# Attention row sums by accumulating DMA, twelve split key tiles of sixteen in a ring of four, one copy of q

**Profile.** The page is one execution under the profiler, slowest core; times in us unless marked ns, Lnnn a source line. Parts: engine busy times, 40 slices in busy tenths (PEclk is TensorE's granted clock), DMA queues, the critical chain, the costliest instruction groups (busy, mean ns, idle before and its releaser), DMA issues. The chain is left out here.

```text
span 2693.8 us, 32626 instructions
## 1 busy us (share of the span) xinstructions
PE 2562.2 (95%) x10837; PEld 1849.5 (69%) x10837; DVE 2153.8 (80%) x3080; ACT 1669.6 (62%) x1914; POOL 2180.4 (81%) x1109
## 2 busy tenths in 40 slices
PE   7986999799999999999999999999999999996998
PEld 2333776677777777777777777776777777764877
DVE  5767676588888888888888888888888888887365
ACT  2234232477767777776777677767767777775165
POOL 2543899299989998998899899889989998997466
PEclk9998999999999999999999999999999999998999
DMA  2002565100000000000000000000000000003721
GB/s 72 0 0 67 162 175 172 34 13 5 9 19 3 13 5 17 5 10 5 17 13 1 21 5 9 5 17 5 9 21 1 13 5 9 1 5 68 250 71 56
DMA packets 122488, 93.73 MB, mean 35 GB/s; under 512 B 55423, under 2 KB 110962, under 8 KB 122067
## 3 DMA queue, kind: packets, MB, share of 16 engines
q1 hardware_dynamic: 119346, 84.43, 11.1%
q0 software_dynamic: 2976, 7.22, 0.8%
HBM read 64.95 MB, written 27.56 MB: 34 GB/s over the span
## 5 line engine op out<-in xcount | busy, mean ns | idle before, releaser
L1940 DVE TENSOR_TENSOR at_top<-at_psum_s,at_top 128x512 f32<-128x512 f32 x960 | 662.0, 690 | 190.1 <-ACT at_prob L1847 166.9
L1847 ACT ACTIVATE at_prob<-at_psum_s 128x1024 f32<-128x1024 f32 x512 | 521.4, 1018 | 347.4 <-PE at_psum_s L883 347.4
L2079 POOL TENSOR_TENSOR at_p_lo<-at_prob,at_p_hi 128x1024 fp32r<-128x1024 f32 x256 | 616.3, 2408 | 4.7 <-PE at_psum_o L883 3.5
L1853 ACT ACTIVATE at_prob<-at_prob 128x1024 f32<-128x1024 f32 x512 | 538.5, 1052 | 109.0 <-DVE at_prob L1929 107.7
L1929 DVE TENSOR_TENSOR at_prob<-at_prob,at_psum_m 128x1024 f32<-128x1024 f32 x512 | 604.0, 1211 | 0.0
L2108 POOL TENSOR_TENSOR at_acc<-at_acc,at_prob 128x1024 f32<-128x1024 f32 x189 | 453.3, 2398 | 82.7 <-ACT at_prob L1853 71.1
L1772 PE MATMUL at_psum_o<-at_prob,at_v 128*128 128x512 f32 x1024 | 483.1, 594 | 7.6 <-issue 3.7
L2112 POOL TENSOR_TENSOR at_acc<-at_acc,at_prob 128x1024 f32<-128x1024 f32 x189 | 454.8, 2406 | 0.0
L881 PE MATMUL at_psum_s<-at_q_hi,sw_gate_up_hi 128*128 128x512 f32 x1024 | 402.6, 393 | 5.4 <-DVE sw_gate_up_lo L1921 5.4
L882 PE MATMUL at_psum_s<-at_q_lo,sw_gate_up_hi 128*128 128x512 f32 x1024 | 401.5, 392 | 0.0
L883 PE MATMUL at_psum_s<-at_q_hi,sw_gate_up_lo 128*128 128x512 f32 x1024 | 400.3, 391 | 0.0
(11 more groups left out here) (348 smaller groups left out, 4602.9 us busy)
## 6 DMA issues: line engine op xcount, KB each, us to landing
ef_gate_up<-in_ef_gate_up SPq DMA_DIRECT2D x8, 1024.0 KB, 13.3
at_wq_split<-lf_pieces SPq DMA_DIRECT2D x8, 512.0 KB, 2.9
at_wk_split<-lf_pieces SPq DMA_DIRECT2D x8, 512.0 KB, 3.4
at_wv_split<-lf_pieces SPq DMA_DIRECT2D x8, 512.0 KB, 3.0
at_wo_split<-lf_pieces SPq DMA_DIRECT2D x8, 512.0 KB, 3.7
at_sum_rows<-at_group_sums SPq DMA_DIRECT2D x256, 2.0 KB, 1.5
ef_down<-in_ef_down SPq DMA_DIRECT2D x8, 512.0 KB, 12.6
ef_rows_in<-ef_zeros SPq DMA_DIRECT2D x23, 128.5 KB, 6.8
```

What stands on the lines that cost most here:

```text
L1847: nc.scalar.activation(pair(u, c, half), psum_s[:, 2 * half:2 * half + 2, :], ACT.Copy).then_inc(kept, 1)
L1853: nc.scalar.activation(part, part, ACT.Exp, scale=SCALE).then_inc(exp_done, 1)
L1940: nc.vector.tensor_tensor(top[:, u % 2, :], psum_s[:, t, :], top[:, u % 2, :], ALU.max).then_inc(maxed, 1)
L2079: nc.gpsimd.tensor_tensor(p_lo[:, at, :], part, p_hi[:, at, :].bitcast(F32), ALU.subtract).then_inc(p_lo_ready, 1)
```

**Starting point.**

- time, median of 3 runs: 2695.34 us (2694.63 to 2697.25)
- the profiled execution: 2695.6 us; its span 2693.8 us
- mean granted TensorE clock: 0.988
- TensorE busy: 2562.2 us, 95%
- VectorE busy: 2153.8 us, 80%
- ScalarE busy: 1669.6 us, 62%
- GpSimd busy: 2180.4 us, 81%
- moved by DMA: 93.73 MB, mean 35 GB/s

**Reference program.**

```python
q = _mxfp4_matmul(x, wq_codes, wq_scales) + bq        # k and v likewise
scores = jnp.einsum('bqhd,bkhd->bhqk', q, k) / jnp.sqrt(jnp.float32(HEAD_DIM))
attn = jax.nn.softmax(scores, axis=-1)
out = jnp.einsum('bhqk,bkhd->bqhd', attn, v).reshape(B, S, NUM_HEADS * HEAD_DIM)
return _mxfp4_matmul(out, wo_codes, wo_scales) + bo
```

**Modification.**

- Three tiles of each step are split instead of two (12 of 16 in a pass). Their parts lie in a ring of four slots; pieces of one or two tiles are made, and a slot is free when TensorE has read that tile (`pair_free`), not when it has done the step.
- The probabilities are added up by DMA: a copy of the first four tiles into `sums` from the SP queue, then six accumulating transfers of two tiles (512 KB) each from GpSimd's queue. GpSimd folds four columns of sums into one.
- q has one buffer; its projection moves from the second step of the pass before to the last one, ahead of the scores.
- ScalarE copies the first tile of a pass to `top`, VectorE did so before.
- The transposed sums are written to the unused half of `top`. The sums of the last pass are turned by TensorE instead of going through memory.
- The reciprocals and the output projection of a pass come one step later.

```diff
-    PAIRED = (2, 2, 2, 2)
-    PAIR_AT = (0, max(PAIRED[0::2]))
-    PAIR_ROOM = PAIR_AT[1] + max(PAIRED[1::2])
+    PAIRED, PAIR_RING = 3, 4
+    def pieces(n):
+        m = PAIRED * n
+        if m % PAIR_RING + 2 <= PAIR_RING:
+            return (0, 2), (2, 1)
+        return (0, 1), (1, 1), (2, 1)
...
-        if c == 1 and u + 1 < U:
+        if c == 3 and u + 1 < U:
             job(("q", *divmod(u + 1, NB)))
...
+            def pair_free(m):
+                n, t = divmod(m, PAIRED)
+                return (pair_read, n * (PAIRED - 1) + t + 1) if t < PAIRED - 1 else (pv_done, n + 1)
+            def wait_sums(eng, u, c, half):
+                if c == 0:
+                    eng.wait_ge(sums_begun, 16 * (u + 1))
+                else:
+                    eng.wait_ge(sums_added[half], 16 * (u * (CH - 1) + c))
...
+                    def begin_sums(u):          # SP queue
+                        sp.wait_ge(exp_done, 2 * u * CH + 2)
+                        if u >= 1:
+                            sp.wait_ge(folded, 2 * u)
+                        sp.dma_start(sums[:], prob[u % 2][:, 0:KPC, :]).then_inc(sums_begun, 16)
...
                     def keep(u, c, half):
...
-                            act.wait_ge(summed, ((u - 2) * CH + c + 1) * 2)
+                        if u >= 2:
+                            wait_sums(act, u - 2, c, half)
                         act.wait_ge(scored, n + 1)
+                        if c == 0 and half == 0:
...
+                            nc.scalar.activation(top[:, u % 2, :], psum_s[:, 0, :], ACT.Copy).then_inc(maxed, 1)
...
+                    def split_hi(u, c, t, count):
+                        n, m = u * CH + c, PAIRED * (u * CH + c) + t + count - 1
+                        act.wait_ge(exp_done, 2 * n + (t + count - 1) // 2 + 1)
+                        if m >= PAIR_RING:
+                            act.wait_ge(*pair_free(m - PAIR_RING))
+                        nc.scalar.activation(p_hi[:, pair_slots(n, t, count), :],
+                                             prob[u % 2][:, c * KPC + t:c * KPC + t + count, :],
+                                             ACT.Copy).then_inc(p_hi_ready, count)
...
-                    def add_up(u, c):
...
-                            nc.gpsimd.tensor_tensor(acc2[:], acc2[:], pair(u, c, 0), ALU.add).then_inc(summed, 1)
-                            split_lo(u, c)
...
-                            nc.gpsimd.tensor_tensor(acc2[:], acc2[:], pair(u, c, 1), ALU.add).then_inc(summed, 1)
...
+                    def add_half(u, c, half):
+                        pool.wait_ge(exp_done, 2 * (u * CH + c) + half + 1)
+                        wait_sums(pool, u, c - 1, half)
+                        pool.dma_start(sums_half(half), pair(u, c, half), accum_op=ALU.add
+                                       ).then_inc(sums_added[half], 16)
+                    def fold(u):
+                        for half in range(2):
+                            wait_sums(pool, u, CH - 1, half)
+                        nc.gpsimd.tensor_tensor(sums_half(0), sums_half(0), sums_half(1), ALU.add).then_inc(folded, 1)
+                        pool.wait_ge(folded, 2 * u + 1)
+                        if u >= 1:
+                            pool.wait_ge(row_sums, 4 * (u - 1) + 1)
+                        nc.gpsimd.tensor_tensor(acc[:], sums[:, 0, :], sums[:, 1, :], ALU.add).then_inc(folded, 1)
...
                         eu, ec = divmod(s - SUB, CH)
-                        if 0 <= eu < U - 1:
-                            add_up(eu, ec)
+                        if 0 <= eu < U:
+                            for half in range(2):
+                                if ec >= 1 and eu < U - 1 and half == 1:
+                                    add_half(eu, ec, 0)
+                                for t, count in pieces(s - SUB):
+                                    if (t >= 2) == half:
+                                        split_lo(eu, ec, t, count)
+                        if ec == 0 and 1 <= eu < U:
+                            fold(eu - 1)
+                        if ec >= 1 and 0 <= eu < U - 1:
+                            add_half(eu, ec, 1)
```

More of the change, by code:

```diff
@@ L1500, in attention, with pair_slots @@
     SUB, PV = 5, 6
-    STEPS = U * CH + 9
-    PAIRED = (2, 2, 2, 2)
-    PAIR_AT = (0, max(PAIRED[0::2]))
-    PAIR_ROOM = PAIR_AT[1] + max(PAIRED[1::2])
-    split_at = {kt: n for n, kt in enumerate(kt for kt in range(KT) if kt % KPC < PAIRED[kt // KPC])}
+    LAST_OUT = (U + 1) * CH + 3
+    STEPS = LAST_OUT + 2
+    PAIRED, PAIR_RING = 3, 4
[4 more added lines that the diff above has]
+        return (0, 1), (1, 1), (2, 1)
+    def pair_slots(n, t, count):
+        at = (PAIRED * n + t) % PAIR_RING
+        return slice(at, at + count)
+    split_at = {kt: n for n, kt in enumerate(kt for kt in range(KT) if kt % KPC < PAIRED)}
     plain_at = {kt: n for n, kt in enumerate(kt for kt in range(KT) if kt not in split_at)}
@@ L1537, in attention @@
             job(("k", u // NB + 1, c))
[L1538 to L1541, removed]
+        if c < 2 and 3 <= u < U + 2:
+            job(("out", u - 3, c))
+        if (u, c) == (U + 1, 2):
+            job(("sum", U - 1))
+        if s >= LAST_OUT:
+            job(("out", U - 1, s - LAST_OUT))
         g, pairs = values(s)
@@ L1617, in attention @@
             exp_done = semaphore("at_exp_done")
-            summed = semaphore("at_summed")
-            sum_ready = semaphore("at_sum_ready")
+            sums_begun = semaphore("at_sums_begun")
+            sums_added = [semaphore(f"at_sums_added{half}") for half in range(2)]
+            folded = semaphore("at_folded")
             row_sums = semaphore("at_row_sums")
-            group_sums_stored = semaphore("at_group_sums_stored")
-            token_sums_loaded = semaphore("at_token_sums_loaded")
+            sums_moved = semaphore("at_sums_moved")
             p_hi_ready = semaphore("at_p_hi_ready")
             p_lo_ready = semaphore("at_p_lo_ready")
-            v_hi_ready = semaphore("at_v_hi_ready")
             pv_done = semaphore("at_pv_done")
+            pair_read = semaphore("at_pair_read")
             oT_hi_ready = semaphore("at_oT_hi_ready")
@@ L1630, in attention @@
             paired_jobs = [n for n in range(KT // 2) if 2 * n in split_at]
-            halves = {key: n for n, key in enumerate(k for k in jobs if k[0] in "qk")}
+            halves = {key: n for n, key in enumerate(k for k in jobs if k[0] in "qk" or k[0] == "v" and k[2] in paired_jobs)}
             first_rows = prob[1][:, 0:2, :].rearrange("p a n -> p (a n)").rearrange("p (j d) -> p j d", j=TPB)
@@ L1640, in attention, with sums_half @@
             whole_gate_up = prob[0][:, 2 * KPC:3 * KPC, :].rearrange("p a n -> p (a n)")
+            def pair_free(m):
[6 more added lines that the diff above has]
+                    eng.wait_ge(sums_added[half], 16 * (u * (CH - 1) + c))
             def probabilities_read(eng, c):
                 eng.wait_ge(pv_done, (U - 2) * CH + c + 1)
-                eng.wait_ge(summed, ((U - 2) * CH + c + 1) * 2)
+                for half in range(2):
+                    wait_sums(eng, U - 2, c, half)
+            def sums_half(half):
+                return sums[:, 2 * half:2 * half + 2, :]
             def pair(u, c, half):
@@ L1693, in _ @@
                             load_v(sp, h // 2 + 1)
+                        u, c = divmod(s - SUB, CH)
+                        if c == 0 and 0 <= u < U - 1:
+                            begin_sums(u)
                         u, c = divmod(s, CH)
-                        if c == 2 and 2 <= u < U + 2:
+                        if c == 3 and 2 <= u < U + 1:
                             move_sums(u - 2)
@@ L1768, in weigh @@
                         half = bass.ts(u // NB % 2, HD)
-                        for t in range(PAIRED[c], KPC):
+                        for t in range(PAIRED, KPC):
                             pe.wait_ge(exp_done, 2 * (u * CH + c) + t // 2 + 1)
@@ L1772, in weigh, with turn_last_sums @@
                             nc.tensor.matmul(psum_o[:], v[:, plain_at[kt], half], prob[u % 2][:, kt, :],
[L1773 to L1777, removed]
+                                             start=(c == 0 and t == PAIRED), stop=False)
+                        n = u * CH + c
+                        for t in range(PAIRED):
+                            pe.wait_ge(p_lo_ready, PAIRED * n + t + 1)
+                            kt, at = c * KPC + t, (PAIRED * n + t) % PAIR_RING
                             last = three(nc, psum_o[:], v_hi[:, split_at[kt], half], v_lo[:, split_at[kt], half],
-                                         p_hi[:, at + t, :], p_lo[:, at + t, :],
-                                         start=False, stop=(c == CH - 1 and t == PAIRED[c] - 1))
+                                         p_hi[:, at, :], p_lo[:, at, :],
+                                         start=False, stop=(c == CH - 1 and t == PAIRED - 1))
```

(49 more changed lines are left out.)

127 lines of the change are left out of this document (53 added, 74 removed).

**Predicted.** TensorE was taken to bound the attention stage, busy 494 of 500 us. 2695 - 41 for cheaper products + 5 for waits = 2659, less the tail: about 2657 us, range 2636 to 2715.

**Outcome.** New time over old: 1.1165, so slower.

The changed kernel takes 3009.46 us (median of 4 runs, 2995.92 to 3021.26) against 2694.99 us before: ratio 1.1165, 95% interval 1.1101 to 1.1229. It is slower by 314 us, and the forecast was 2657 us, faster.

A forecast was written before the change was run, and what follows sets the result against it.

The forecast's parts named there:

- TensorE is the limit: Attention stage: TensorE busy 494 of 500 us, while VectorE, ScalarE and GpSimd have 66, 142 and 50 us left.
- a plain tile turned into a split one gives back 0.16 us: TensorE, attention stage: 256 key tiles go from plain float32 to three split products, about 0.16 us less each, 41 us.
- GpSimd would have less to do than before: GpSimd, attention: loses seven 2.4 us additions; gains four split tiles of half 2.41 us, a larger fold and six transfer issues.
- the opening copy takes 5.8 us and each round of additions 5 to 7 us: DMA transfers of 4 MB a pass: an opening copy of about 5.8 us, then three adding rounds, inside 30 us.
- a saving in the last pass: Last row sums no longer make the trip through memory, which may give 1 or 2 us more.
- the danger is order, not load: GpSimd waits for each transfer ahead of its last split piece, and only four split slots exist; 5 us allowed.
- 5 us in all: Allowance added to the forecast for GpSimd's waits for transfers and for having only four split slots.
- The 8 us a pass in which ScalarE was idle: ScalarE's room in each pass of about 30 us, against some 2 us for four more split tiles and one copy.
- the strongest way to the other side: Fold and opening copy or slow adding transfer hold GpSimd; TensorE waits 90 us, kernel near 2744 us; slower 0.18.

**Why the prediction was wrong.**

The forecast was 2657 us in a range of 2636 to 2715, with a chance of 0.76 for faster; the kernel takes 3009, 314 us more than before.

**The main cause.** Six accumulating transfers of 512 KB and an opening copy of 1 MB in each pass keep the DMA engines 62% busy (4% before), and the 2 KB stores of the row sums then land in a median of 4.0 us instead of 1.5, the longest in 7.9. The order of work leaves one step between VectorE's reduction of the sums and its reciprocal, and VectorE is there 6.1 us after the reduction (median). It waited 140 us in all for the sums, in 54 of 63 passes, with the maximum and the subtraction for the other engines behind it. With the reduction and its stores one step earlier, and every transfer as large as before, the kernel took 2823 us: 186 of the 314 us are this hand-off. With the additions cut to 32 KB each and the order left alone it took 2872 us (one run), so 138 us are the delay by the traffic. The rest is the place of the reduction in VectorE's order, whatever the traffic: with small additions, the step earlier still brought 44 us (2872 to 2827). With the sums a step early, the size of the additions made no difference that is seen (2827 small, 2823 full). The waits that went with the place of the reduction are ScalarE's ahead of its copy to `top` (88 us to none) and part of VectorE's for the high part of q (129 to 61 us); they were not taken apart. The Trainium skill says in DMA: Bandwidth & Descriptors, Issuing engines are not separate DMA queues, that transfers started by different engines run on the same 16 DMA engines and interleave; the trace agrees, since the stores come from the SP queue and the additions from GpSimd's, and with the additions cut to 32 KB the stores landed in a median of 1.5 us again.

**The second cause.** The third split tile in a ring of four slots. With the sums in time, going back to two split tiles brought 107 us, in spite of 41 us more of products, so it cost 148. Two split tiles in a ring of three slots, where the wait for a slot within the step is there and the third tile's work is not, took 150 us more than in four slots; the third tile's work without the wait, in spare buffers, 32 us more. The wait costs, and the work only a little. Three split tiles with six slots, where no tile waits for a slot read in the same step, were not run; whether they keep the gain is not shown.

**The rest.** The one q costs 10 us (2716 to 2706). The last 10 us against the kernel before (2706 to 2696) were not taken apart. So the 314 us are 186 + 148 - 41 + 10 + 10, with a difference of 1 by rounding. The shares hold for this order of taking things back: with the sums left late, two split tiles instead of three brought only 65 us (2944, one run), as VectorE's wait for the sums grew from 140 to 201 us.

Step by step:

- That TensorE is the limit, and a plain tile turned into a split one gives back 0.16 us, 41 us in all. Right: a block of one plain and three split tiles takes 2.95 us after, 3.11 before for two and two. But it is a gain only while TensorE is the limit, and at 446 us busy of 500 it no longer was.
- That GpSimd would have less to do than before. Right: 1948 us busy in the whole kernel instead of 2180. No gain came of it, as GpSimd was not the limit. Its single-tile pieces cost more than half a double one (1.46 us against an estimated 1.2), which its busy time had room for.
- That the opening copy takes 5.8 us and each round of additions 5 to 7 us. Right, or nearly: the copy takes 5.0 us and one addition 5.4; a round is two of them, the second issued some 2 to 3 us behind the first in GpSimd's timeline, so a round takes an estimated 7 to 8 us. What was left out is what this traffic does to others. The trip of the small sums was counted only as a saving in the last pass, though it had gone through DMA engines that were 4% busy, and the change puts 4 MB a pass beside it.
- That the danger is order, not load, and that 5 us in all are enough for GpSimd's waits and the four slots. This is the step that failed, in two terms of the sum. The wait for one of four slots was named and sized at next to nothing; the third split tile in that ring cost 148 us. The hand-off of the row sums had no term at all; it cost 186 us, and 138 of them came from the load on the DMA engines, which the sentence ruled out. The 8 us a pass in which ScalarE was idle were read as room. Most of it (347 us over the 64 passes) lay in front of the score copies, and a wait for a slot placed between two of those copies holds the second one up.
- That the strongest way to the other side is the fold and the opening copy holding GpSimd, so that TensorE waits for the low parts, with 2744 us. Wrong in the place and the size. TensorE waited 35 us for low parts in the whole of the changed kernel, against the 90 of that estimate, and the loss was 314 us and not some 50. What GpSimd's waits for its transfers are worth beside three split tiles stays open: with small additions and the sums in time the kernel was no faster (2827 against 2823 us), but those waits had stayed too (131 against 138 us).

**What to carry to other kernels.**

A short transfer on the path of an in-order engine is priced by what else the DMA engines will be moving, not by its own size: when a change adds bulk traffic, look up every small transfer's landing time and how much room it has, and give it a second step ahead of time. A ring with one slot more than a step uses makes the writer wait for the reader inside the step; put that wait where nothing that other engines need stands behind it, or keep twice the slots (here this was run with two slots in use, not with three). When the limit's work is cut by one or two per cent, an allowance of a few microseconds for new waits has to be argued wait by wait, since one of 1 us in each of 64 passes is already more than the gain.

**What the runs showed of the hardware that was not expected.**

TensorE's clock fell after such a wait, and the wait then cost more than its own length. In one pass of the changed kernel TensorE stood idle for 4.59 us until 1519.31, behind VectorE's wait for the row sums. The windows view ahead of that idle time, right after it, and later:

```profile
1508.00:1514.50 6.50, 6.50 (x32) 5.13 (x30) 1.38 (x2) 2.66 (x4) 4.62 (x4) 1.00 0.94 170
1519.30:1524.50 5.20, 5.19 (x12) 3.77 (x12) 4.45 (x8) 4.78 (x7) 4.63 (x3) 0.50 0.00 0
1525.00:1530.00 5.00, 5.00 (x21) 3.76 (x20) 3.72 (x6) 3.78 (x6) 4.69 (x4) 1.00 0.33 125
```

TensorE was busy throughout the first window, at a granted clock of 1.00 (2.4 GHz); after the idle time the clock is 0.50 (1.2 GHz). The twelve score products that begin at 1519.31 take 5.27 us until the next group begins at 1524.58; the same twelve took 2.75 us from 1508.14 to 1510.89. Over the stage the granted clock was 0.98 to 0.99 in the changed kernel; with the reduction of the sums one step earlier it was 1.00. TensorE's busy time for the same 11,097 products went from 2623.5 to 2567.0 us with it, so the lower clock can be at most some 57 of the 186 us (an estimate; no run shows its part alone). The Trainium skill (TensorE: Matmul & The Clock Gate, Part 1) has the same two levels and gives the lower one for an idle TensorE, the higher for a busy one; these rows agree.

The first of these windows also shows the DMA engines 94% busy: the 62% of the stage are a mean, and while additions are in flight the small transfers meet engines that have hardly a gap.

The accumulating transfers take a median of 5.4 us for 512 KB with at most two of them in flight, and 2.5 us for 32 KB; issuing one keeps GpSimd busy for 1.0 us (996 ns). A plain copy of 1 MB took 5.0 us. By the shares of the DMA queues, an accumulated byte takes the engines about 1.6 times as long as a copied one (an estimate: cutting the additions took the GpSimd queue from 205.43 MB and 36.3% of 2994 us to 19.64 MB and 6.1% of 2870 us, and the change itself took the other queue from 84.43 MB and 11.1% of 2694 us to 150.48 MB and 16.8% of 2994).
